# Four stages ahead of an attention block merged into its first batch

## The edit

The stages 0 and 1 and their two barriers are gone. `x`, the tables, and the loads behind them are split and reordered: batch 0's tokens, four 128-column tables, the projection weights and the norm weights come first. Batch 0 is normed, transposed and projected; batches 1 to 3 are normed and transposed between the parts of batch 0's latents. The query weights are folded behind that in banks 4 to 7, the value weights between the query products and their transposes in banks 4, 5, 0, 1. The normed tokens lie in another buffer (`late`), since the folding weights are still live in `r1`. Three barriers of later stages are renumbered, and the drain at the very end is dropped.

```diff
-        xn, _ = carve(r1, 0, (TILES, DIM))
+        xn, _ = carve(late, 0, (TILES, DIM))
...
         def issue_loads(sp):
+            load(sp, "first", x[:, 0:TB, :], tokens[:, 0:TB, :])
+            load(sp, "first", tables[:, 0:4 * P], a["tables"][:, 0:4 * P])
+            load(sp, "first", w_a[:], a["w_a"])
+            load(sp, "first", qn1[:], ...)   # and qn2, kvn
+            load(sp, "x", x[:, TB:TILES, :], tokens[:, TB:TILES, :])
             load(sp, "prep", wqbT, a["w_qbT"])
             load(sp, "prep", wkvT, a["w_kvT"])
-            load(sp, "prep", w_o, ...)
-            load(sp, "x", x[:], ...)
-            load(sp, "tables", tables[:], a["tables"])
-            load(sp, "attn", w_a[:], a["w_a"])
+            load(sp, "tables", tables[:, 4 * P:], a["tables"][:, 4 * P:])
             load(sp, "attn", wqe1[:, :, KVL:QE], a["w_qr"][0:P])
             load(sp, "attn", wqe2[0:QL2, :, KVL:QE], a["w_qr"][P:QL])
+            load(sp, "w_o", w_o, ...)
...
+        N0 = [Norm("n0", 0, (6, 7))]
+        for b in range(1, BATCH):
+            N0.append(Norm("n0", TB * b, ((6, 7), (4, 5))[b % 2], N0[0].done))
...
+        def prep_queries(pe):
+            loaded(pe, "prep")
+            pe.wait_ge(N0[0].done["row"], BATCH + 1)
+            pe.wait_ge(N0[0].done["row_v"], BATCH - 1)
             for h in range(HEADS):
                 c = (h % 8) * KVL
-                nc.tensor.matmul(bank[h // 8][:, c:c + KVL], wqbT[:, h, 0:P], wkvT[:, 0, h, :], ...)
+                nc.tensor.matmul(bank[4 + h // 8][:, c:c + KVL], wqbT[:, h, 0:P], wkvT[:, 0, h, :], ...)
...
+        VO_BANKS = (4, 5, 0, 1)
+        def prep_values(pe):
+            loaded(pe, "w_o")
+            pe.wait_ge(prep_out, 4)
+            pe.wait_ge(A["kr"], 1)
+            for m, at in enumerate(VO_BANKS):
+                for h in range(4 * m, 4 * m + 4):
...
+                    last = nc.tensor.matmul(bank[at][r:r + KVL, c:c + DIM], wkvT[:, 1, h, :], w_o[:, h, :], ...)
+                last.then_inc(prep_w, 1)
...
         # TensorE, att_tensor
             def first_queries(b):
                 for i in range(TB):
...
                     q_product(g, i, 7 - i % 2)
+                if b == 0:
+                    prep_values(pe)
                 pe.wait_ge(A["kr"], b + 1)
...
+            loaded(pe, "first")
+            for k in range(KC):
+                norm_tensor(pe, N0[0], 0, xn[:, 0:TB, :], k)
             project(0)
+            pe.wait_ge(consts, 2)
+            for b in (1, 2):
+                for k in range(KC):
+                    norm_tensor(pe, N0[b], b, xn[:, TB * b:TB * (b + 1), :], k)
             mean_squares(0, 0)
+            pe.wait_ge(N0[0].done["row"], 2)
+            pe.wait_ge(N0[0].done["row_v"], 2)
+            for k in range(KC):
+                norm_tensor(pe, N0[3], 3, xn[:, TB * 3:, :], k)
             mean_squares(0, 1)
+            prep_queries(pe)
             row_values(0)
+            loaded(pe, "attn")
+            pe.wait_ge(prep_out, 4)
             first_queries(0)
+            pe.wait_ge(prep_out, 8)
+            pe.wait_ge(consts, 4)
+            loaded(pe, "ffn0")
...
         # ScalarE, att_scalar
+            norm_root(act, N0[0], 0)
+            norm_evacuate(act, nc.scalar.copy, N0[0], 0, 0)
+            for b in range(1, BATCH):
+                norm_root(act, N0[b], b)
             squares(0)
+            norm_evacuate(act, nc.scalar.copy, N0[1], 1, 0)
+            norm_evacuate(act, nc.scalar.copy, N0[2], 2, 0)
+            for k in range(KC):
+                norm_evacuate(act, nc.scalar.copy, N0[3], 3, k)
             root(0, 0)
             root(0, 1)
+            prep_queries_out(act)
             row_values(0)
             first_queries(0)       # with prep_values_out(act) between its copies
...
         # VectorE, att_vector
+            loaded(dve, "first")
+            for i in range(TB):
+                norm_stats(dve, N0[0], 0, i)
+            norm_variance(dve, N0[0], 0)
+            norm_apply(dve, N0[0], 0, xn[:, 0:TB, :])
+            norm_evacuate(dve, nc.vector.tensor_copy, N0[0], 0, 1, row="row_v")
+            loaded(dve, "x")
+            for b in range(1, BATCH):
+                for i in range(TB):
+                    norm_stats(dve, N0[b], b, i)
+                norm_variance(dve, N0[b], b)
+            for b in range(1, BATCH):
+                norm_apply(dve, N0[b], b, xn[:, TB * b:TB * (b + 1), :])
+            norm_evacuate(dve, nc.vector.tensor_copy, N0[1], 1, 1, row="row_v")
+            norm_evacuate(dve, nc.vector.tensor_copy, N0[2], 2, 1, row="row_v")
+            inverse(0, 0)
+            loaded(dve, "tables")
             rope_keys(0)
-            inverse(0, 0)
             latents(0, 0)
             inverse(0, 1)
             latents(0, 1)
```

More of the change, by code:

```diff
@@ L240, in build @@
         passed = {k: sem(f"passed_{k}") for k in ("act", "dve", "pe")}
-        loads = {k: sem(f"load_{k}") for k in ("x", "tables", "prep", "attn", "ffn0", "mamba", "ffn1", "out")}
-        stage_done = [sem(f"stage_done{i}") for i in range(4)]
+        loads = {k: sem(f"load_{k}") for k in ("first", "x", "tables", "prep", "attn", "w_o", "ffn0", "mamba", "ffn1", "out")}
+        stage_done = [sem(f"stage_done{i}") for i in range(2)]
         def hold(eng, who, s, value):
@@ L249, in stage_end @@
         def stage_end(eng, n):
-            eng.drain().then_inc(stage_done[n % 4], 1)
+            eng.drain().then_inc(stage_done[n], 1)
         def stage_start(eng, n, engines=4):
-            if n:
-                eng.wait_ge(stage_done[(n - 1) % 4], engines * ((n - 1) // 4 + 1))
+            eng.wait_ge(stage_done[n - 1], engines)
         block = ctx.enter_context(nc.Block())
@@ L270, in issue_loads @@
         def issue_loads(sp):
+            tokens = a["x"].rearrange("(t p) c -> p t c", p=P)
+            load(sp, "first", x[:, 0:TB, :], tokens[:, 0:TB, :])
+            load(sp, "first", tables[:, 0:4 * P], a["tables"][:, 0:4 * P])
+            load(sp, "first", w_a[:], a["w_a"])
+            load(sp, "first", qn1[:], a["q_norm"].rearrange("(p o) -> p o", o=1)[0:P])
+            load(sp, "first", qn2[:], a["q_norm"].rearrange("(p o) -> p o", o=1)[P:QL])
+            load(sp, "first", kvn[:], a["kv_norm"].rearrange("(p o) -> p o", o=1))
+            load(sp, "x", x[:, TB:TILES, :], tokens[:, TB:TILES, :])
             load(sp, "prep", wqbT, a["w_qbT"])
             load(sp, "prep", wkvT, a["w_kvT"])
-            load(sp, "prep", w_o, a["w_o"].rearrange("(h p) n -> p h n", p=P))
-            load(sp, "x", x[:], a["x"].rearrange("(t p) c -> p t c", p=P))
-            load(sp, "tables", tables[:], a["tables"])
-            load(sp, "attn", w_a[:], a["w_a"])
+            load(sp, "tables", tables[:, 4 * P:], a["tables"][:, 4 * P:])
             load(sp, "attn", wqe1[:, :, KVL:QE], a["w_qr"][0:P])
             load(sp, "attn", wqe2[0:QL2, :, KVL:QE], a["w_qr"][P:QL])
-            load(sp, "attn", qn1[:], a["q_norm"].rearrange("(p o) -> p o", o=1)[0:P])
-            load(sp, "attn", qn2[:], a["q_norm"].rearrange("(p o) -> p o", o=1)[P:QL])
-            load(sp, "attn", kvn[:], a["kv_norm"].rearrange("(p o) -> p o", o=1))
+            load(sp, "w_o", w_o, a["w_o"].rearrange("(h p) n -> p h n", p=P))
             load(sp, "ffn0", gateT[:], a["gateT"].rearrange("(k p) n -> p k n", p=P))
@@ L306, in loaded @@
             eng.wait_ge(loads[key], total_loads[key])
[L308 to L351, removed]
+        total_loads = {"first": 96, "x": 16, "tables": 16, "prep": 32, "attn": 32, "w_o": 16, "ffn0": 80, "mamba": 112, "ffn1": 112}
@@ L354, in build, with __init__ @@
         class Norm:
-            def __init__(self, name, at, banks):
-                self.done = {k: sem(f"{name}_{k}") for k in ("stat", "root", "xn", "tr", "row")}
+            def __init__(self, name, at, banks, done=None):
+                self.done = done or {k: sem(f"{name}_{k}") for k in ("stat", "root", "xn", "tr", "row")}
                 self.banks = banks
@@ L392, in norm_tensor, with norm_evacuate @@
             last.then_inc(N.done["tr"], 1)
-        def norm_evacuate(eng, copy, N, b, k, at=None):
+        def norm_evacuate(eng, copy, N, b, k, at=None, row="row"):
             at = N.banks[k] if at is None else at
             eng.wait_ge(N.done["tr"], KC * b + k + 1)
-            copy(xnT[:, k, row_tokens(b)], bank[at][:]).then_inc(N.done["row"], 1)
+            copy(xnT[:, k, row_tokens(b)], bank[at][:]).then_inc(N.done[row], 1)
         NORM_STEPS = 2 * TB + 2
+        N0 = [Norm("n0", 0, (6, 7))]
+        N0[0].done["row_v"] = sem("n0_row_v")
+        for b in range(1, BATCH):
+            N0.append(Norm("n0", TB * b, ((6, 7), (4, 5))[b % 2], N0[0].done))
         N1 = Norm("n1", 2 * TB, (6, 6))
@@ L406, in build @@
         consts = sem("consts")
-        def prep_tensor(pe):
+        prep_out = sem("prep_out")
+        def prep_queries(pe):
             loaded(pe, "prep")
+            pe.wait_ge(N0[0].done["row"], BATCH + 1)
```

(69 more changed lines are left out.)

## The program it belongs to

```python
xn = layernorm(x)                            # x: (4, 512, 256)
q  = rmsnorm(xn @ w_qa) @ w_qb               # 16 heads, 128 plain + 64 rotated
kv = xn @ w_kva                              # 64 latent + 64 rotated key
k_nope, v = split(rmsnorm(kv[..., :64]) @ w_kvb)
attn = softmax(mask(q @ k.T * scale))        # causal
x  = x + (attn @ v) @ w_o
# then: x += experts(layernorm(x)); x += state_space(layernorm(x)); x += ffn(layernorm(x))
```

## The kernel as it stood

| what | before |
|---|---|
| median of 3 runs | 1374.85 us |
| profiled execution, its own time | 1375.84 us |
| its span | 1374.0 us |
| TensorE matmul busy (PE) | 1238.8 us, 90% |
| VectorE busy (DVE) | 812.7 us, 59% |
| ScalarE busy (ACT) | 454.5 us, 33% |
| GpSimd busy (POOL) | 376.4 us, 27% |
| mean granted TensorE clock | 0.962 |
| TensorE busy in 0 to 15.9 us | 0.00 us |
| TensorE busy in 36.9 to 42.2 us | 0.00 us |
| TensorE busy in 62.0 to 69.4 us | 0.00 us |

### Profiler output for the unedited kernel

The page is one execution under the profiler, slowest core; times in us unless marked ns, Lnnn a source line. Parts: engine busy times, 40 slices in busy tenths (PEclk is TensorE's granted clock), DMA queues, the critical chain, the costliest instruction groups (busy, mean ns, idle before and its releaser), DMA issues.

```text
span 1374.0 us, 19426 instructions
## 1 busy us (share of the span) xinstructions
PE 1238.8 (90%) x6002; PEld 766.6 (56%) x6002; DVE 812.7 (59%) x2227; ACT 454.5 (33%) x1038; POOL 376.4 (27%) x464
## 2 busy tenths in 40 slices
PE   5599999998999999998998999997378899899988
PEld 4356656555665555555656677774144446455454
DVE  1547775788677966786442333334467765776531
ACT  0255534544354525553201111110142432524310
POOL 0042204254143614254160000002466162420200
PEclk9799999999999999999998999999578999999999
DMA  9999999999800100001237888882222011000000
GB/s 311 412 421 420 420 420 421 420 419 418 335 1 9 66 20 1 1 31 62 79 116 225 281 258 259 266 266 96 63 63 69 11 44 54 23 24 16 0 16 16
DMA packets 89261, 235.48 MB, mean 171 GB/s; under 512 B 12736, under 2 KB 23648, under 8 KB 88800
## 3 DMA queue, kind: packets, MB, share of 16 engines
q1 hardware_dynamic: 70752, 192.54, 38.2%
q0 software_dynamic: 9216, 25.18, 5.7%
q10 hardware_dynamic: 9216, 16.78, 3.2%
HBM read 66.70 MB, written 167.77 MB: 171 GB/s over the span
## 4 chain that ended last, share of the span: by engine, by line
PE 65%; DVE 21%; issue 4%; POOL 3%; DMA 2%; SPq 2%; ACT 1%; ACTq 0%; POOLq 0%; DVEq 0%
PE bank L540 4%; PE bank L501 4%; PE bank L628 4%; PE bank L1259 4%; PE bank L502 4%; PE bank L566 4%; DVE negmax L842 3%; PE bank L1239 3%; PE bank L1511 3%; DVE r L853 3%; PE bank L1500 3%; PE bank L1494 3%; PE bank L549 3%; PE bank L1545 2%; PE bank L1655 2%
## 5 line engine op out<-in xcount | busy, mean ns | idle before, releaser
L700 ACT ACTIVATE r<-bank,negmax 128x128 f32<-128x128 f32 (+3 forms) x256 | 135.1, 528 | 173.7 <-DVE negmax L842 173.2
L540 PE MATMUL bank<-r 128*128 128x512 f32 (+3 forms) x512 | 184.3, 443 | 0.0
L842 DVE TENSOR_REDUCE negmax<-bank 128x1 f32<-128x128 f32 (+3 forms) x256 | 124.1, 485 | 41.4 <-PE bank L541 38.8
L937 POOL TENSOR_TENSOR r<-r,tables 128x256 f32<-128x256 f32 x56 | 42.2, 753 | 328.9 <-ACT r L683 328.7
L549 PE MATMUL bank<-tables,r 128*128 128x128 f32 x640 | 115.1, 278 | 12.2 <-DVE r L853 11.6
L1149 POOL DMA_INDIRECT sent<-r,slots x96 | 94.0, 979 | 101.3 <-DVE slots L1077 41.6
L1157 POOL DMA_INDIRECT w2buf<-sent,slots x48 | 49.4, 1030 | 253.5 <-ACTq L1320 232.7
L1340 DVE COPY r<-bank 128x512 f32<-128x512 f32 x64 | 41.2, 686 | 121.0 <-PE bank L1265 75.0
L549 PEld LDWEIGHTS bank<-tables,r 128*128 128x128 f32 x640 | 72.6, 141 | 65.9 <-DVE r L853 31.6
L853 DVE TENSOR_SCALAR r<-r,rrow 128x128 f32<-128x128 f32 (+3 forms) x256 | 103.5, 404 | 0.3
L540 PEld LDWEIGHTS bank<-r 128*128 128x128 f32 x512 | 77.8, 191 | 23.6 <-issue 18.7
(11 more groups left out here) (261 smaller groups left out, 2378.3 us busy)
## 6 DMA issues: line engine op xcount, KB each, us to landing
sent<-gath SPq DMA_DIRECT2D x8, 16384.0 KB, 93.4
r<-waT_dram SPq DMA_DIRECT2D x64, 304.0 KB, 3.3
r<-sent SPq DMA_DIRECT2D x64, 256.0 KB, 3.3
sent<-r ACTq DMA_DIRECT2D x64, 256.0 KB, 4.4
w2buf<-wcT_dram SPq DMA_DIRECT2D x64, 48.0 KB, 3.7
r<-w_o_dram SPq DMA_DIRECT2D x1, 2048.0 KB, 14.2
x<-x_dram SPq DMA_DIRECT2D x1, 2048.0 KB, 19.7
sent<-gath SPq DMA_DIRECT2D x2, 1024.0 KB, 62.9
```

The source lines that it names most:

```text
L540: nc.tensor.matmul(at[:, 0:n], QT[g % 2][:, h, i * P:(i + 1) * P], KT[:, 0:n], start=True, stop=False)
L700: nc.scalar.activation(prob[:, u % 4, 0:(i + 1) * P], bank[SCORE[u % 4]][:, 0:(i + 1) * P], ACT.Exp, bias=negmax[:, u:u + 1], scale=1.0, a ...
L842: nc.vector.tensor_reduce(negmax[:, u:u + 1], bank[SCORE[u % 4]][:, 0:(i + 1) * P], axis=AX.X, op=ALU.max, negate=True).then_inc(A["max"], 1)
```

## On the chip

Run time went down by 1.4%.

The changed kernel takes 1356.26 us (median of 7 runs, 1352.41 to 1357.42), against 1375.66 us for the kernel before in the same comparison (8 runs, 1370.97 to 1378.05). The ratio is 0.9858, with a 95% interval of 0.9843 to 0.9874: 19.4 us less. The profiled execution itself took 1352.58 us, with a span of 1350.7 us.

The account below looks back on a forecast made before the run. A chain of waits, with no engine full, bounded the stretch to the first score; loads, norms, projection, TensorE's folds and products summed to 65 us against 82.9, 18 us gained: 1356.5 us, between 1351 and 1362.

Parts of the forecast that it names:

- first loads at 7.5 us: Start of the kernel: the first loads, about 1.15 MB, were put as landed at 7.5 us.
- Batch 0's normed and transposed tokens: After the first loads: statistics 2.2 us, table load and root 1.6, applying 1.4, transposes and copy 2.4, reaching 15.1 us.
- Projection until 20.5: Batch 0's projection on TensorE, behind its transposed tokens: 5.4 us, ending at 20.5 us.
- Latents at 41: VectorE's arm: other tiles' statistics and applies until near 28, then two reciprocals of 3.35 us and small steps, ending at 41.
- TensorE is the longer arm: Before the first score: TensorE's norm transposes, query fold and copies last until 50 us, against VectorE's latents at 41.
- The query products: TensorE, behind the query fold and its copies: 6.9 us at full clock, against 9.6 before.
- 1 us for a clock that falls in gaps: Allowance on TensorE's path for its clock falling in gaps: 1 us, taking about 64 to 65 us.
- The value fold: TensorE, between query products and their transposes: 4.5 us, as in the kernel before.
- the way to a slower kernel: New gaps keep TensorE's clock at half: fold up to 16.5 us more, other pieces some 6, about 1379 us; slower: chance 0.02.
- The shift reaches the end nearly whole.: Behind the first score: later stages are released by their own predecessors, so the 18 us gain reaches the end nearly whole.

## Looking back

### Why the prediction was right, and where its terms were off

The forecast was 1356.5 us, in a range of 1351 to 1362, and 1356.26 us were measured. The mechanism was right. That the number is right to 0.3 us is in part luck: the front gained 4 us more than forecast, and about 3 us of that don't show in the medians.

**The main cause.** The change gains because TensorE idles far less for what loads and other engines do ahead of the attention. Up to the first score its idle time fell from 34.2 to 15.2 us, its busy time from 48.55 to 45.40, and the first score came 22.1 us earlier: 19.0 us of it are idle time, 3.1 us shorter matmuls. What was forecast as the mechanism (the stretch ahead of the first score is a chain of waits, and the new order overlaps them) is what the runs show. No single part does it. With the fold of the query weights held back until VectorE had finished batch 0's latents, 11.1 us of the gain were lost. With batch 0 projected behind all norms, 11.8 us were lost. With the merged order but the old order of loads, all of it was lost (1375.99 us), though VectorE's first wait there is some 5 us longer than it need be, for small norm weights that were loaded last. With the new order of loads alone, nothing was gained (1375.82 us). With the old order of work and loads, but waits on single producers in place of the two front barriers, the kernel took 1367.21 us, 8.8 us less than before by the ratio, and its first score came 6.9 us earlier. So the barriers were worth under half by themselves. The losses overlap and exceed the gain when added. Batch 0 first, with nothing else changed, was not run.

**The path, step by step.** The step "first loads at 7.5 us" came out at 7.0; the rate that it was taken from gives 1.15 / 4.6 x 14.2 = 3.5 us for these bytes, and the rest of the 7.5 had no working. Batch 0's normed and transposed tokens were put at 15.1 us and were there at 13.7, mostly because 1.6 us had been counted for ScalarE's table load and root: the table was loaded at 0.7 to 2.0 us, under the wait for the loads, and the root took 0.2. "Projection until 20.5" came out at 21.6: the projection took 7.8 us, not 5.4, as a part of it ran at 0.85 us for one pass of 512 columns and the rest at 0.43. The two errors nearly cancel. "Latents at 41" came out at 40.2. "TensorE is the longer arm" was right: the fold ended at 43.6. It was off in size at the fold. I had it start at 31, behind the last copy of normed tokens; it started at 29.2, straight behind the mean squares. I had it take 16.5 us, as before; it took 14.4. With the copies it was done at 45.8 and not at 50. The query products took 8.9 us where I had 6.9 and, apart from it, 1 us for a clock that falls in gaps: they began at half clock, as in the kernel before. The value fold took 3.7 where I had 4.5. So the first score was put at 65 and came at 60.6: a front gain of 22.1 us where 18 was forecast.

**The mis-sized term: the fold's length and its clock.** I carried 16.5 us for the 16 pairs of the query fold over as a time at full clock (the profile lists 1.00 for that stretch), and named as the way to a slower kernel that gaps might keep the clock at half and cost 16.5 us more. The durations rule that out: 16.5 us already was the time at half clock. A pair is the matmuls of one head against both parts of its query weights. One pair before, by start and duration, and then two pairs of the changed kernel around 32.3 us:

```profile
17.03 0.62 PE bank L412 x2
17.65 0.41 PE bank L414 x2
```

```profile
31.72 0.36 PE bank L380 x2
32.09 0.26 PE bank L382 x2
32.34 0.62 PE bank L380 x2
32.96 0.41 PE bank L382 x2
```

Two stretches of the changed kernel's fold, and one with the first query products, show the clock (length; busy PE, PEld, DVE, ACT, POOL; granted clock, DMA share, GB/s):

```profile
29.20:32.30 3.10, 3.10 (x22) 2.42 (x21) 3.07 (x3) 0.63 (x1) 0.00 (x0) 1.00 1.08 366
32.30:43.60 11.30, 11.30 (x46) 8.72 (x45) 7.07 (x7) 0.63 (x1) 0.00 (x0) 0.50 1.06 379
...
45.80:49.50 3.70, 3.70 (x5) 1.63 (x6) 0.00 (x0) 0.17 (x1) 0.00 (x0) 0.52 1.02 420
```

At 1.00 (2.4 GHz) a pair of fold matmuls takes 0.36 + 0.26 = 0.62 us; at 0.50 (1.2 GHz) it takes 0.62 + 0.41 = 1.03 us. Before, every pair took 1.03 us. The query products begin at 0.52: until 49.5 us a pass of 512 columns takes about twice the 0.43 us of the later ones. The Trainium skill says in "TensorE: Matmul & The Clock Gate", Part 1, that the array's default state is the throttled one and that activity releases it. The kernel before agrees with the first half, as its first pairs, straight from idle, took 1.03 us. With the second it doesn't: the pairs behind them took 1.03 us too, through 16.36 us in which TensorE is shown busy. And in the changed kernel the clock fell 3.1 us into the fold, with TensorE busy without a gap from 24.1 us on. With ten wide matmuls on zeros put into the kernel before ahead of its fold, ending 2.88 us ahead of it, only the first matmul took the short time and the pairs behind it 1.03 us. What lets the clock fall in this fold no run here isolates.

**"The shift reaches the end nearly whole."** 19.4 of 22.1 us were measured, and the interval of the ratio (17.3 to 21.6 us) just leaves 22.1 out. In the profiled pair the shift arrives whole: 1374.0 - 1350.7 = 23.3 us. From the first matmul of batch 0's causal mask to the end the eight profiles (both kernels and six variants) have 1289.9 to 1294.1 us, without order by kernel (the kernel before 1291.0, the changed one 1289.9). The changed kernel's profiled execution was among its fastest. So about 3 us separate the front gain of one profile from the gain of the medians. Whether other executions lose them in the front, by their clock, or behind it stays open, since each kernel has one profile.

### What to carry to other kernels

Ahead of a long pipelined stage, sum the idle time of its bounding engine by what ended it, and put independent work for that engine over the waits. One part may be worth little alone: here the new order of loads gave nothing, and waits in place of barriers under half. The order of loads has to follow the new order of work, small weights included: with the old one the whole gain was gone. Before a duration is carried over as "at full clock", compare it with the same instruction elsewhere in the trace, or with a matmul whose two times are known.

### What the runs showed of the hardware

The granted clock that the profile lists isn't to be trusted in the first stretch of the span. The kernel before, its fold:

```profile
15.94:32.30 16.36, 16.36 (x66) 12.72 (x68) 6.82 (x34) 0.00 (x0) 0.53 (x2) 1.00 1.08 302
```

It lists 1.00 for pairs of 1.03 us, the same time that a pair takes at a listed 0.50 in the changed kernel from 32.3 us on. The same holds in the changed kernel, where 1.00 is listed for the projection while its passes of 512 columns go from 0.85 to 0.43 us. The durations decide.

TensorE shown 100% busy can be at half clock: 11.30 us at 0.50 in the changed kernel's fold, where the clock fell with no gap ahead, and 15.20 us at 0.50 in the fold of the kernel before with ten wide matmuls and a gap of 2.88 us ahead of it.

A fill of GpSimd appears to slow some of VectorE's operations. Twelve normalizing operations of 128x256 took 5.82 us in the changed kernel, where a fill of 1.80 us and one of 0.67 us on GpSimd began at 20.56 and 22.30 us:

```profile
19.56 5.82 DVE L343 TENSOR_SCALAR late<-x,mv,rstd 128x256 f32<-128x256 f32 x12
```

In the merged kernel with the old order of loads the fills came at 31.1 to 33.3 us, and the same twelve took 3.94 us:

```profile
43.45 3.94 DVE L343 TENSOR_SCALAR late<-x,mv,rstd 128x256 f32<-128x256 f32 x12
```

The 1.9 us lie in the chain of waits, ahead of the norm transposes. In that merged kernel the fills fell on other operations: a scaling of 128x4 values, which takes 0.17 us elsewhere, took 0.65 us, while the statistics beside the same fill took 1.40 us, as without one.

```profile
32.22 0.65 DVE L332 TENSOR_SCALAR rvar<-mv 128x4 f32<-128x4 f32 x1
```

Two variants of the changed kernel, with their fills at 19.7 to 22.5 us, have 5.79 us for the twelve. This is a reading of four traces, and no run moved the fills alone. The Trainium skill says in "SBUF — State Buffer", "Who interferes with whom", that only the port pair that VectorE and GpSimd share causes contention on the engines' side; the traces agree in direction, with 1.9 us lost beside 2.41 us of fills, but which ports these instructions used they don't show.
